# Four graph layers in one kernel: the first attention layer also writes its rows in slot order, the second reads own rows from there and spreads own scores by a backward scan

**Profiler page.** One profiled execution on the slowest core, in us unless ns is written; L12 is line 12 of the kernel. 1 busy time (PEld: TensorE's weight loads), 2 busy tenths in 40 slices (PEclk: granted clock), 3 DMA queues, 4 the chain that ended last, 5 costly groups with the idle time before them and its releaser, 6 DMA issues. The chain is left out here.

```text
span 6444.1 us, 85587 instructions
## 1 busy us (share of the span) xinstructions
PE 4316.1 (67%) x17854; PEld 2819.5 (44%) x17854; DVE 4661.4 (72%) x15966; ACT 2955.8 (46%) x7609; POOL 4279.6 (66%) x3928
## 2 busy tenths in 40 slices
PE   5579675338888856573222388888667777488886
PEld 3357453216666645452111255555444444244443
DVE  8878776766776767794333388888778888587776
ACT  1246364323333335463222277777634444344443
POOL 3767365647777767576888645555577777577775
PEclk8789897559999978896565577777755555588886
DMA  2542446985444448465666467777644444233332
GB/s 74 146 82 68 73 134 178 317 228 154 134 134 136 123 140 245 132 179 153 144 143 139 108 255 264 273 265 267 254 146 133 140 132 133 71 113 108 108 106 66
DMA packets 762249, 998.57 MB, mean 155 GB/s; under 512 B 353701, under 2 KB 561775, under 8 KB 749436
## 3 DMA queue, kind: packets, MB, share of 16 engines
q1 hardware_dynamic: 581916, 647.65, 32.1%
q0 software_dynamic: 180064, 348.06, 19.7%
HBM read 571.34 MB, written 480.27 MB: 163 GB/s over the span
## 5 line engine op out<-in xcount | busy, mean ns | idle before, releaser
L1601 PE MATMUL l_acc<-l_x,l_same 128*128 128x256 f32 x1200 | 416.8, 508 | 579.8 <-DMA l_x<-h_rows,l_at 485.5
L1935 PE MATMUL n_prod<-wg,n_xT 128*128 128x264 f32 x1568 | 642.7, 549 | 0.0
L1860 POOL TENSOR_SCALAR n_h<-n_rec 128x1024 f32<-128x1024 f32 x98 | 277.0, 2826 | 509.0 <-ACT n_rec L1884 509.0
L1601 PEld LDWEIGHTS l_acc<-l_x,l_same 128*128 128x128 f32 x1200 | 293.6, 257 | 677.9 <-DMA l_x<-h_rows,l_at 269.2
L1526 POOL DMA_INDIRECT l_x<-h_rows,l_at x400 | 445.7, 1114 | 131.2 <-issue 117.6
L760 PE MATMUL so_rank<-so_hot,ltri 128*128 128x256 bf16 x800 | 268.9, 336 | 342.9 <-DVE so_hot L658 337.4
L552 DVE BATCH_NORM_STATS2 n_stats<-n_x 128x6 f32<-128x256 f32 x1176 | 412.8, 413 | 45.3 <-DMA n_x<-a_rows 36.4
L1935 PEld LDWEIGHTS n_prod<-wg,n_xT 128*128 128x128 f32 x1568 | 362.3, 255 | 118.3 <-issue 35.8
L1536 POOL DMA_INDIRECT a_rows<-l_h,l_at_last x200 | 321.1, 1605 | 61.0 <-issue 60.0
L1689 DVE SCALAR_TENSOR_TENSOR l_square<-l_total 128x256 f32<-128x256 f32 x600 | 219.9, 421 | 194.2 <-ACT l_total L1647 194.2
L1647 ACT ACTIVATE l_total<-l_acc 128x1024 f32<-128x1024 f32 x150 | 152.9, 1020 | 436.4 <-PE l_acc L1601 435.7
(11 more groups left out here) (451 smaller groups left out, 14318.3 us busy)
## 6 DMA issues: line engine op xcount, KB each, us to landing
x_rows<-n_rec SPq DMA_DIRECT2D x98, 1056.0 KB
h_rows<-l_h SPq DMA_DIRECT2D x100, 512.0 KB
l_old<-h_rows SPq DMA_DIRECT2D x100, 512.0 KB
n_x<-x_in SPq DMA_DIRECT2D x98, 512.0 KB
a_rows<-n_y SPq DMA_DIRECT2D x98, 512.0 KB, 5.0
n_x<-a_rows SPq DMA_DIRECT2D x98, 512.0 KB
x_rows<-n_x SPq DMA_DIRECT2D x98, 512.0 KB
out<-n_y SPq DMA_DIRECT2D x98, 512.0 KB
```

The lines of the kernel that those rows point to most:

```text
L1601: last = pe.matmul(acc[:, t.slot(accs), k, :], same[:, t.slot(4), k, :], x[:, t.slot(4), k, :], start=True, stop=True)
L1860: pool.tensor_scalar(h[:, u, :, :], rec[:, t.slot(6), :, HALF:HALF + D], 0.0, None, ALU.max).then_inc(s("relu"), 1)
L1935: last = pe.matmul(prod[:, k, 0:HALF], xT[:, u, f, k * P:(k + 1) * P], c.wg[:, f, :], start=False, stop=(f == 1))
```

**Timings so far.**

| | us |
|---|---|
| time, median of 3 (lowest, highest) | 6429.88 (6424.52, 6432.95) |
| the profiled execution, its own time | 6445.83 |
| its span | 6444.1 |

**Computes.**

```
# first attention layer (4 heads): h = x @ W; scores of source + destination; every node has a self loop
e = leaky(a_src[src] + a_dst[dst]);  alpha = softmax of e over the edges of one dst
out = segment_sum(h[src] * alpha, dst);  out = l2_normalize(relu(out + bias))
x = layernorm(x + out)
# second attention layer (8 heads), no self loop
s_u = x @ W_u.T + b_u ;  s_v = x @ W_v.T
e = leaky(s_u[src] + s_v[dst])
probs = exp(e - segment_max(e, dst)) / segment_sum(...)
out = segment_sum(xh[src] * probs, dst)
x = layernorm(x + out)
```

**Change tried.** Preparation stores one more row of data, `joins`: 1 where a slot has the same destination as the next one, 0 at the last slot of a run; `is_last` holds 1 at the last slots. The first attention layer multiplies the scale of its layer norm by `is_last`, so that rows of other slots become zero, and the sync engine stores the 512 rows of each group contiguously to `own_rows`. The second layer loads its own rows from there with one plain transfer a group in place of four indirect ones. Their scores are right at the last slot of a run and zero elsewhere; a scan from the back carries them over the run. As a run may go on in the next group, the score that each group's scan starts from, that of the destination of the group's last slot, is computed once, ahead of the loop, for all 50 groups. VectorE, no longer ScalarE, takes the scores out of `ps_score`.

```diff
@@ index_phase @@
+            dve.tensor_copy(joins[0:half, :, :], nextT[0:half, :, :]).then_inc(joined, 1)
...
+                dve.tensor_scalar(side["is_last"][:, h * half:(h + 1) * half], turn2[:, h, 0:half], FAR, None, ALU.is_lt)
@@ attention_two @@
+            def store_own(t):
+                sp.wait_ge(s("y_done"), t.g + 1)
+                sp.dma_start(edge_rows(c.own_dram, t.g), y[:, t.slot(4), :, :]).then_inc(kept[t.slot(4)], 16)
+            weave(sp, [stage(0, load), stage(10, store_own)])
...
+                chained("only_last", dve.tensor_tensor(rs[:, u, :], rs[:, u, :], side["is_last"][:, bass.ds(t.g * K4, K4)], ALU.mult), t.g)
                 row_shift(dve, off[:, u, :], mv[:, u], rs[:, u, :], s, "b", t.g)
@@ attention_three, GpSimd @@
-                for to, kind, got in ((xs[:, v], OTHER, got_s[v]), (xd[:, v], OWN, got_d[v])):
-                    for k in range(K4):
-                        pool.indirect_dma_start(to[:, k, :], None, c.x3_dram[:, :],
-                                                bass.IndirectOffsetOnAxis(ap=at[:, u, kind, k:k + 1], axis=0)).then_inc(got, 16)
+                for k in range(K4):
+                    pool.indirect_dma_start(xs[:, v, k, :], None, c.x3_dram[:, :],
+                                            bass.IndirectOffsetOnAxis(ap=at[:, u, k:k + 1], axis=0)).then_inc(got_s[v], 16)
...
+            pool.wait_ge(s("end_at"), 1)
+            pool.indirect_dma_start(end_row[:, :], None, c.x3_dram[:, :], bass.IndirectOffsetOnAxis(ap=end_at[:, 0:1], axis=0))\
+                .then_inc(s("end_row"), 16)
@@ attention_three, sync engine @@
+                sp.dma_start(joins[0:H, t.slot(2), :], side["joins"][bass.ds(t.g * ROWS, ROWS)].rearrange("(o n) -> o n", o=1)
+                             .to_broadcast([H, ROWS])).then_inc(keyed[t.slot(2)], 16)
+
+            def load_own(t):
+                if not t.early(8):
+                    sp.wait_ge(s("summed"), t.g - 7)
+                sp.dma_start(xd[:, t.slot(8), :, :], edge_rows(c.own_dram, t.g)).then_inc(got_d[t.slot(8)], 16)
...
+            weave(sp, [stage(0, load_own), stage(0, load)])
@@ attention_three, TensorE @@
                 pe.wait_ge(s("e_raw"), t.g)
-                for i, (n, f) in enumerate((n, f) for n in range(2) for f in range(2)):
-                    last = pe.matmul(ps_score[0:H, :], c.wuv[:, f, n * H:(n + 1) * H], xT[:, n, f, :], start=(i == 0), stop=(i == 3))
+                for f in range(2):
+                    for n in range(2):
+                        last = pe.matmul(ps_score[32 * n:32 * n + H, :], c.wuv[:, f, n * H:(n + 1) * H], xT[:, n, f, :],
+                                         start=(f == 0), stop=(f == 1))
                 last.then_inc(s("scores"), 1)
@@ attention_three, ScalarE @@
-            def raw(t):
-                act.wait_ge(s("scores"), t.g + 1)
-                if not t.early(2):
-                    act.wait_ge(s("below"), t.g - 1)
-                act.activation(e[0:H, t.slot(2), :], ps_score[0:H, :], ACT.Identity, bias=c.bu_col[0:H, :]).then_inc(s("e_raw"), 1)
...
-            weave(act, [stage(0, places), stage(3, raw), stage(6, totals, 0), stage(2, copy, 0), stage(6, totals, 1), stage(2, copy, 1),
+            weave(act, [stage(0, places), stage(6, totals, 0), stage(2, copy, 0), stage(6, totals, 1), stage(2, copy, 1),
@@ attention_three, VectorE @@
+            def own_scores(t):
+
+                u = t.slot(2)
+                dve.wait_ge(s("scores"), t.g + 1)
+                dve.wait_ge(keyed[u], 48 * (t.turn(2) + 1))
+                if not t.early(2):
+                    dve.wait_ge(s("below"), t.g - 1)
+                chained("own_score", dve.tensor_tensor_scan(own_score[0:H, u, :][:, ::-1], joins[0:H, u, :][:, ::-1],
+                                                            ps_score[32:32 + H, :][:, ::-1], end_score[0:H, bass.ds(t.g, 1)],
+                                                            ALU.mult, ALU.add), t.g)
+                chained("e_raw", dve.scalar_tensor_tensor(out=e[0:H, u, :], in0=ps_score[0:H, :], scalar=c.bu_col[0:H, :],
+                                                          in1=own_score[0:H, u, :], op0=ALU.add, op1=ALU.add), t.g)
+
             def maxima(t):
                 u = t.slot(2)
-                dve.wait_ge(s("e_raw"), t.g + 1)
-                dve.wait_ge(keyed[u], 32 * (t.turn(2) + 1))
+                own_scores(t)
```

More of the change, by code:

```diff
@@ L387, in index_phase @@
         keyed, turned, keyedT, stored = c.sem(name + "keyed"), c.sem(name + "turned"), c.sem(name + "keyedT"), c.sem(name + "stored")
-        cuts = c.sb(name + "cuts", [P, 2, P], ctx=ctx)
+        cuts, joins, joined = c.sb(name + "cuts", [P, 2, P], ctx=ctx), c.sb(name + "joins", [P, 2, P], ctx=ctx), c.sem(name + "joined")
         loaded, marked, back = c.sem(name + "loaded"), c.sem(name + "marked"), c.sem(name + "ix_back")
@@ L416, in _ @@
             dve.tensor_scalar(cuts[0:half, :, :], nextT[0:half, :, :], -LOW, LOW, ALU.mult, ALU.add).then_inc(marked, 1)
+            dve.tensor_copy(joins[0:half, :, :], nextT[0:half, :, :]).then_inc(joined, 1)
+            dve.wait_ge(joined, 1)
             dve.wait_ge(marked, 2)
@@ L446, in _ @@
             sp.dma_start(side["cuts"][0:1].rearrange("(o n) -> o n", o=1), sentinels[0:1, 0:1]).then_inc(stored, 16)
-            sp.wait_ge(stored, 80)
+            sp.wait_ge(joined, 1)
+            sp.dma_start(side["joins"][:].rearrange("(h t p) -> t h p", h=2, p=P), joins[0:half, :, :]).then_inc(stored, 16)
+            sp.wait_ge(stored, 96)
 def boundary_phase(c, name, side):
@@ L1969, in attention_two @@
         got_s, sent = ([s(f"{n}{u}") for u in range(4)] for n in ("got_s", "sent"))
-        got_d = [s(f"got_d{u}") for u in range(8)]
+        got_d, kept = [s(f"got_d{u}") for u in range(8)], [s(f"kept{u}") for u in range(4)]
         split = lambda v: v.rearrange("p k (h d) -> p k h d", h=H)
@@ L2012, in load @@
                              .to_broadcast([H, ROWS + 1])).then_inc(keyed[t.slot(2)], 16)
-            weave(sp, [stage(0, load)])
+            def store_own(t):
+                sp.wait_ge(s("y_done"), t.g + 1)
+                sp.dma_start(edge_rows(c.own_dram, t.g), y[:, t.slot(4), :, :]).then_inc(kept[t.slot(4)], 16)
+            weave(sp, [stage(0, load), stage(10, store_own)])
+            for v in range(4):
+                sp.wait_ge(kept[v], len(range(v, GROUPS, 4)) * 16)
         @block.tensor
@@ L2211, in finish @@
                     dve.wait_ge(sent[v], t.turn(4) * 16 * K4)
+                    dve.wait_ge(kept[v], t.turn(4) * 16)
                 dve.wait_ge(s("rn"), t.g + 1)
@@ L2598, in attention_three @@
         xs, xd = sb("xs", [P, 8, K4, D]), sb("xd", [P, 8, K4, D])
-        at, at_last = sb("at", [P, 4, 2, K4], I32), sb("at_last", [P, 4, K4], I32)
-        keys, cuts = sb("keys", [P, 2, ROWS]), sb("cuts", [H, 2, ROWS + 1])
+        at, at_last = sb("at", [P, 4, K4], I32), sb("at_last", [P, 4, K4], I32)
+        keys, cuts, joins = sb("keys", [P, 2, ROWS]), sb("cuts", [H, 2, ROWS + 1]), sb("joins", [H, 2, ROWS])
+        end_key, end_at, end_row = sb("end_key", [GROUPS, 2]), sb("end_at", [GROUPS, 1], I32), sb("end_row", [GROUPS, D])
+        end_T, end_score, own_score = sb("end_T", [P, 2, GROUPS]), sb("end_score", [H, GROUPS]), sb("own_score", [H, 2, ROWS])
         same, cont = sb("same", [P, 4, K4, P]), sb("cont", [P, 4, K4, P])
@@ L2631, in gather @@
                     pool.wait_ge(s("msg"), t.g - 7)
-                    pool.sem_inc(s("issuing"), 1)
-                    pool.wait_ge(s("summed"), t.g - 7)
                 pool.sem_inc(s("issuing"), 1)
-                for to, kind, got in ((xs[:, v], OTHER, got_s[v]), (xd[:, v], OWN, got_d[v])):
-                    for k in range(K4):
-                        pool.indirect_dma_start(to[:, k, :], None, c.x3_dram[:, :],
-                                                bass.IndirectOffsetOnAxis(ap=at[:, u, kind, k:k + 1], axis=0)).then_inc(got, 16)
+                for k in range(K4):
+                    pool.indirect_dma_start(xs[:, v, k, :], None, c.x3_dram[:, :],
+                                            bass.IndirectOffsetOnAxis(ap=at[:, u, k:k + 1], axis=0)).then_inc(got_s[v], 16)
             def scatter(t):
@@ L2659, in load @@
                              .to_broadcast([H, ROWS + 1])).then_inc(keyed[t.slot(2)], 16)
-            weave(sp, [stage(0, load)])
+                sp.dma_start(joins[0:H, t.slot(2), :], side["joins"][bass.ds(t.g * ROWS, ROWS)].rearrange("(o n) -> o n", o=1)
[4 more added lines that the diff above has]
+                sp.dma_start(xd[:, t.slot(8), :, :], edge_rows(c.own_dram, t.g)).then_inc(got_d[t.slot(8)], 16)
+            sp.dma_start(end_key[:, :], side["keys"][1:EP + 1].rearrange("(g r) -> g r", r=ROWS)[:, ROWS - 2:ROWS]).then_inc(s("end_key"), 16)
+            weave(sp, [stage(0, load_own), stage(0, load)])
         @block.tensor
@@ L2666, in turn @@
                 v = t.slot(8)
```

(43 more changed lines are left out.)

**Forecast.** The prediction took GpSimd's issues, 16.0 us a group, to bound the kernel before, and a closed TensorE-VectorE loop after. 6430 + 120 (loop) + 100 (clock) + 15 (stores, masks, group-end scores) = 6665 us, range 6520 to 6790.

**After the run.** New time over old: 1.0315, so slower.

| | before | after |
|---|---|---|
| time, median (lowest, highest), us | 6427.2 (6416.08, 6432.95), 4 runs | 6620.83 (6611.92, 6637.94), 4 runs |
| ratio to before (95% interval) | | 1.0315 (1.0293 to 1.0337), slower |
| the profiled execution, us | 6445.83 | 6611.92 |
| first attention layer, first gather to first gather of the next layer, us | 910.1 | 912.2 |
| second attention layer, first gather to the end, us | 858.4 | 1041.0 |

The change cost 193.6 us by the medians. The two profiled executions lie 166 us apart: the layers ahead of the attention layers ended 18.6 us earlier in the one after (11 us of it in a node pass whose code did not change, with another share of half clock), the first attention layer took 2.1 us more and the second 182.6 us more. So the answer lies in the second layer.

What follows compares the result with a forecast made beforehand.

Steps and rivals of the forecast that it cites:

- this closed loop: Second attention layer: TensorE's scores wait for VectorE's late copy, VectorE's messages for TensorE's turned weights; 18.4 us a period.
- The sum for a group: Second attention layer: 18.4 us a period at full clock, plus an estimated 2 us a group for lost clock.
- GpSimd is relieved of four of its twelve transfers a group: Second attention layer: four issues of about 1.28 us each go, so GpSimd falls from 16.0 to about 11 us a group.
- The loop of the two engines at full clock: Second attention layer: TensorE 7.57 us, VectorE 8.89, plus 1.27 and 0.68: 18.4 us a period, 2.4 above 16.0.
- The clock that falls in TensorE's wait: Second attention layer: TensorE idles some 6 us a period and loses clock; estimated 2 us a group, 100 us more.
- The difference of a group counted for all fifty groups: Second attention layer: 2.4 us a group from the loop counted over 50 groups, 120 us; the clock adds 100 us.
- 15 us for storing the own rows, the masks and the scores of the group ends: First-layer stores, extra masks and group-end scores ahead of the second layer: an estimated 15 us together.
- The way to a faster kernel: Second attention layer: if TensorE's scores run ahead, VectorE's 14.5 us a group sets the pace, about 6370 us; chance faster 0.14.

**Why the direction was right, and which of its terms were not.**

**The main cause.** With the change VectorE takes the scores out of the one score buffer, after its carry, late in the iteration in which TensorE wants to write the next scores first; and VectorE's messages of that iteration wait for weights that TensorE turns behind those scores. Neither can run ahead of the other. In 600 us of the second attention layer TensorE waited 216 us ahead of the scores, 7.2 us a group, and each of these waits ended with VectorE's copy. Keeping the scores of even and odd groups in separate partitions, with no work added or removed, took the kernel from 6620.83 to 6446.37 us, 174 of the 194 us, and the layer from 1041.0 back to 858.8 us, against 858.4 before the change. With the single buffer kept and the scores only moved behind the turned weights in TensorE's list, the kernel took 6512.97 us. The reverse also holds: the kernel before, with nothing changed but that copy (0.74 us a group) made by VectorE, took 6639.54 us against 6430.36. The Trainium skill, Perfetto Trace Analysis, section Optimizing Tensor Performance, asks for independent matmul groups to rotate through different PSUM banks, so that the emptying of one overlaps the products of the next. What rotates here is partitions within one bank, and that overlap alone gave the 174 us, which agrees.

**The forecast, 6665 us with a range of 6520 to 6790 against 6620.83 measured, named this closed loop.** The direction, the cause and the range held. The sum for a group, 18.4 us at full clock and 2 for the clock, came close to the measured 20.5 us by luck, because its errors offset each other: measured are 16.9 us at full clock, 2.9 for the clock and 0.7 for idle time of VectorE at the end of its program loop, which it passes once every eight groups.

**GpSimd is relieved of four of its twelve transfers a group: right.** Its issues in 600 us fell from 444 to 238, 37.5 groups before and 30 after. It had filled that stretch before with 16.0 us a group; now it idles 2.7 us ahead of each scatter.

**The loop of the two engines at full clock, forecast 18.4 us a group: too long by 1.5 us.** With 32 products that nobody reads put into TensorE's wait, its granted clock was 0.95, and a group whose scores ran at full clock took 16.94 us. The mis-sized term is the score products: 3.60 us taken from the trace before, 1.89 us in the new kernel at full clock. The change writes the two products (source and own scores) to partitions 0 to 7 and 32 to 39, in turn, where before all four went to partitions 0 to 7. The forecast carried the old duration over, though the diff shows the new partitions. The same eight instructions of 128x512 now take about half the time; the order of the four products changed along with their partitions, and no run separates the two. The Trainium skill, TensorE: Matmul & The Clock Gate, section Part 3: Packing small matmuls — row/col tiling, says that small products with different tile positions run concurrently in the array; 3.60 against 1.89 us agrees.

**The clock that falls in TensorE's wait, forecast 2 us a group, 100 us in all: too small a unit, nearly the right total.** TensorE ran its scores at half clock (1.2 GHz) behind each of its 30 waits of about 7 us: 3.2 to 3.6 us where full clock (2.4 GHz) takes 1.89, and 1.25 us for the two products of a sum where full clock takes 0.71. Between two passages of the end of VectorE's program loop a group took 19.8 us (scores from 5994.89 to 6133.62, seven groups), against the 16.94 us at full clock, so 2.9 us. In all, the unread products brought back 91 us (6620.83 to 6529.44), and the granted clock of the stretch rose from 0.72 to 0.95. The Trainium skill, TensorE: Matmul & The Clock Gate, section What's actually happening, calls half rate the default that activity releases, with 1.2 and 2.4 GHz as the two states; that products whose result nobody reads made this kernel faster agrees.

**The difference of a group counted for all fifty groups: too many.** A group went from 16.2 to 20.5 us, 4.3 us more, and the layer grew by 182.6 us, which is 42 times that. Part of it is the start: VectorE's first carry came 32 us behind the layer's first gather, where it came 46 us behind it before. At the end the last two groups were as long as before (15.3 and 13.5 us, against 15.0 and 13.6).

**15 us for storing the own rows, the masks and the scores of the group ends: an upper bound.** The scores at the group ends put 8.1 us between the layers (13.3 us before, 21.4 after, from the last scatter's end to the first gather). Storing the own rows cost nothing that shows: from its first gather to its last scatter the first attention layer took 895.8 us before and 889.8 after, with the DMA share up from 0.43 to 0.53. Both together are the 2.1 us more from first gather to first gather. Of the extra row of data in the preparation the traces tell nothing apart.

**The way to a faster kernel, forecast 6370 us if the scores ran ahead: missed by 76 us.** It added up VectorE's busy time, 14.5 us a group (its own terms, 12.4, 1.27 and 0.68, give 14.3; measured are 14.4). With the scores in two places a group took 16.5 us: VectorE's instructions with the small gaps between them come to about 15 us, it still waits a little for the weights when TensorE is at half clock, and about 4 us at each end of its program loop, eight groups apart, add 0.5 us a group. So VectorE's pace lands where GpSimd's was, 16.2 us, and the 200 indirect transfers taken away win nothing even then. The change traded GpSimd's limit for one of VectorE of the same size, and the loop came on top.

**What to carry to other kernels.**

Before a copy out of PSUM is moved to another engine, write down who waits for it and at which place of its list the new engine makes it: a 0.74 us instruction made at the wrong place cost 209 us here, and a second place for the scores in the changed kernel gave back 174 of its 194 us. When an issue limit is lifted, the gain ends at the next engine's period with its gaps and waits, not at its busy time. A duration taken from the trace before need not hold where output partitions, order or clock change: here 3.60 us became 1.89 at the same clock, and 3.59 at half of it.

**What the runs showed of the hardware.**

- Four 128x512 f32 products (eight instructions in the trace) into partitions 0 to 7 took 3.60 us at full clock; split over partitions 0 to 7 and 32 to 39 in turn, so in another order, 1.89 us. At half clock they took up to 6.54 and 3.59 us.
- VectorE idled about 4 us at each of the three passages of its loop end in the second attention layer (3.79, 3.86 and 4.08 us with the change, 3.70 to 3.88 us in the kernel before with just the one more VectorE instruction a group), where the kernel before showed 0.5 us. No instruction or semaphore in the trace ends that time. What causes it was not tried.

```profile
5928.63 0.42 DVE L2778 TENSOR_TENSOR l_carry<-l_total,l_fade 32x256 f32<-32x256 f32 x1 [0.50 <-issue]
```

```profile
5992.26 0.42 DVE L2813 TENSOR_TENSOR l_carry<-l_total,l_fade 32x256 f32<-32x256 f32 x1 [3.79 <-issue]
```

The first row is the kernel before, the second the kernel after, each the carry behind a loop end in the timeline. In the changed kernel TensorE's wait around this point was 10.44 us instead of about 7, so once every eight groups most of VectorE's 3.79 us shows in TensorE's wait.
